# Scores of a head group made key block by key block, P times V in four column tiles, row sums from pair sums

### Which function is being tuned?

```python
Q = (query @ w_q.T + b_q).reshape(Bq, Nq, 16, 32).transpose(0, 2, 1, 3)
K = (key @ w_k.T + b_k).reshape(Bq, -1, 16, 32).transpose(0, 2, 1, 3)
V = (value @ w_v.T + b_v).reshape(Bq, -1, 16, 32).transpose(0, 2, 1, 3)
scores = jnp.einsum('bhqd,bhkd->bhqk', Q, K) / np.sqrt(D_K)
attn = jax.nn.softmax(scores, axis=-1)
ctx = jnp.einsum('bhqk,bhkd->bhqd', attn, V)
...
x = x + jnp.tanh(g_xattn[0]) * (ctx @ w_o.T + b_o)
x = x + jnp.tanh(g_ffn[0]) * ffn(layernorm(x))      # top 2 of 8 experts, SwiGLU
```

### Which lines change?

In a group, step and slot change places for the transposed scores and the exponentials: slot `r` of a group makes key block `r` of its four heads, one head in each step. So one slot leaves key block `r` of four heads, and a slot later P times V takes V alone, 32 columns of a head, in four column tiles that accumulate over the group's four slots in the same bank. The ones beside V, their copies on Pool and the packing DMAs of the products go. Pool adds the exponentials of key blocks 0 and 1, and of 2 and 3, for each head; TensorE multiplies these pair sums by ones in four column tiles, twice in a group, into the bank that the turned maxima also use. ScalarE's two copies out of a group are now one of the products and one of the sums. The turn of the maxima moves from step 1 to step 3 of the group's first slot, their copy to the next slot's step 0; the reciprocals, their spreading, Pool's product and what follows are placed later as well, and so is the previous sequence's work (27 becomes 30, and so on).

```diff
-        v_in = sb("v_in", [P, KB, HALF * HD])
-        v_ones = [sb(f"v_ones_{i}", [P, KB, HALF, 2 * HD]) for i in range(2)]
+        v_half = [sb(f"v_half_{i}", [P, KB, HALF * HD]) for i in range(2)]
-        p_exp = sb("p_exp", [P, 2, 2, KB, S])
-        staged = sb("staged", [P, 2, S])
-        o_pack = sb("o_pack", [P, 2, S])
+        p_exp = sb("p_exp", [P, GH, KB, S])
+        p_sum = sb("p_sum", [P, GH, 2, S])
+        staged_o = sb("staged_o", [P, 2, S])
+        staged_s = sb("staged_s", [P, S])
...
-        PROJECT_AT = [divmod(27 + 4 * t + g, KB) for t in range(TT) for g in range(NG)]
+        PROJECT_AT = [divmod(30 + 4 * t + g, KB) for t in range(TT) for g in range(NG)]
...
+                def stack_sums():
+                    n = h // GH - 2
+                    part = n % 2
+                    sp.wait_ge(sums_staged, NG * b + n + 1)
+                    sp.sem_inc(v_begun, 1)
+                    at_least(sp, recip_done, NG * b + n - 1)
+                    sp.dma_start(sums[:, part, :], staged_s[0:P:HD, :]).then_inc(sums_stacked[part], 16)
...
-                if not first and not tail and h in (0, 2):
-                    sp.wait_ge(st_done, KB * (u - 2))
-                    load_stacks(b, H + h - 4)
+                if not first and not tail and h in (0, 2, 4):
+                    sp.wait_ge(st_done, STEPS * (NG * b + (h - 6) // GH + 1))
+                    load_stacks(b, H + h - 6)
...
-                if h % GH == 0 and group_exists(b, h // GH):
+                if h % GH == 1 and group_exists(b, h // GH):
                     place_m_rows()
-                if h % GH == 0 and group_exists(b, h // GH - 2):
+                if h % GH == 1 and group_exists(b, h // GH - 2):
                     spread_recip()
...
-                        if h % GH == 1 and kb == 3:
+                        if h % GH == 2 and kb == 2:
                             part = n % 2
-                            group_stacked(pool, o_stacked, 32, G)
+                            pool.wait_ge(o_staged, G + 1)
                             pool.wait_ge(recip_spread[part], 16 * groups_of_parity(b, n))
                             at_least(pool, ot_lo_ready, G)
-                            pool.tensor_tensor(o_t[:], o_pack[:, part, :], recip_rows[:, part, :], ALU.mult).then_inc(o_norm_ready, 1)
-                        if h % GH == 3 and kb == 0:
+                            pool.tensor_tensor(o_t[:], staged_o[:, part, :], recip_rows[:, part, :], ALU.mult).then_inc(o_norm_ready, 1)
+                        if h % GH == 3 and kb == 2:
...
+                    if h % 2 == 1 and group_exists(b, (h - 2) // GH):
+                        presum(b, (h - 2) // GH, (h - 2) % GH // 2, kb)
...
+            def presum(b, n, a, j):
+                G = NG * b + n
+                pool.wait_ge(exp_done, STEPS * G + GH * (2 * a + 1) + j + 1)
+                at_least(pool, summed, 2 * (G - 1) + a + 1)
+                pool.sem_inc(group_begun, 1)
+                pool.tensor_tensor(p_sum[:, j, a, :], p_exp[:, j, 2 * a, :], p_exp[:, j, 2 * a + 1, :], ALU.add).then_inc(presummed, 1)
...
+                        if kb == 0:
+                            at_least(act, pv_done, KB * (G - 1) + r + 1)
+                        if r % 2 == 0:
+                            at_least(act, presummed, 2 * GH * (G - 1) + GH * (r // 2) + kb + 1)
+                        act.activation(p_exp[:, kb, r, :], st_ps[:, kb % 2, :], ACT.Exp, scale=SCALE).then_inc(exp_done, 1)
+                    if kb == 3 and h % GH == 2 and group_exists(b, h // GH - 1):
+                        n = h // GH - 1
+                        act.wait_ge(pv_done, KB * (NG * b + n + 1))
+                        at_least(act, o_norm_ready, NG * b + n - 1)
+                        act.activation(staged_o[:, n % 2, :], pv_ps[:], ACT.Copy).then_inc(o_staged, 1)
+                    if kb == 1 and h % GH == 0 and group_exists(b, h // GH - 2):
+                        n = h // GH - 2
+                        act.wait_ge(summed, 2 * (NG * b + n + 1))
+                        at_least(act, sums_stacked[(n - 1) % 2], 16 * groups_of_parity(b, n - 1))
+                        act.activation(staged_s[:], turn_ps[:], ACT.Copy).then_inc(sums_staged, 1)
-                    if kb == 2 and h % GH == 0 and group_exists(b, h // GH):
+                    if kb == 0 and h % GH == 1 and group_exists(b, h // GH):
...
-                    if kb == 3 and h % GH == 2 and group_exists(b, h // GH - 2):
+                    if kb == 1 and h % GH == 3 and group_exists(b, h // GH - 2):
 
                         g = (h // GH - 2) % NG
                         act.wait_ge(o_norm_ready, NG * b + h // GH - 1)
...
-                    if h % GH == 0 and kb == 1 and group_exists(b, h // GH - 2):
+                    if h % GH == 1 and kb == 1 and group_exists(b, h // GH - 2):
...
                         dve.reciprocal(recip[:, part, :], sums[:, part, :]).then_inc(recip_done, 1)
...
-                        hw, w = (h - 2) % H, u - 2
-                        if kb == 0 and hw % GH == 0:
-                            n = (h - 2) // GH
+                        w = u - 2
+                        n, r = divmod(h - 2, GH)
+                        hw, blk = GH * (n % NG) + kb, slice(r * P, r * P + P)
+                        if kb == 0 and r == 0:
                             pe.wait_ge(m_row_placed[n % 2], 16 * groups_of_parity(b, n))
                         at_least(pe, exp_done, KB * w + kb - 1)
                         pe.matmul(st_ps[:, kb % 2, :], kst[0:SK + 1, hw, blk], qst[0:SK + 1, hw, :], start=True, stop=True).then_inc(st_done, 1)
-                    if kb == 1 and h % GH == 0 and group_exists(b, h // GH):
+                    if kb == 3 and h % GH == 0 and group_exists(b, h // GH):
                         n = h // GH
                         pe.wait_ge(max_done, KB * (u + AHEAD))
                         at_least(pe, m_row_ready, NG * b + n)
+                        at_least(pe, sums_staged, NG * b + n - 1)
                         pe.transpose(turn_ps[0:GH * KB, 0:P], m_cols[:, n % 2, :], ident).then_inc(m_turned, 1)
-                    if kb == 3 and h % 2 == 1 and head_exists(b, h - 3):
-                        pair_values(b, h, h - 3, 0)
-                    if kb == 3 and h % 2 == 0 and head_exists(b, h - 4):
-                        pair_values(b, h, h - 4, 2)
+                    if kb == 2 and group_exists(b, (h - 3) // GH):
+                        group_values(b, (h - 3) // GH, (h - 3) % GH)
+                    if kb == 0 and h % GH == 2 and group_exists(b, h // GH - 1):
+                        group_sums(b, h // GH - 1, 0)
+                    if kb == 0 and h % GH == 0 and group_exists(b, h // GH - 2):
+                        group_sums(b, h // GH - 2, 1)
...
-            def pair_values(b, h, h0, kb0):
...
-                for kb in range(kb0, kb0 + 2):
-                    for t in range(2):
-                        last = pe.matmul(pv_ps[2 * HD * t:2 * HD * t + 2 * HD, :], v_ones[half][:, kb, hv + t, :],
-                                         p_exp[:, par, t, kb, :], start=(kb == 0), stop=(kb == KB - 1))
+            def group_values(b, n, r):
...
+                pe.wait_ge(exp_done, STEPS * G + GH * r + GH)
+                for j in range(GH):
+                    cols = slice(HD * (first_head + j), HD * (first_head + j) + HD)
+                    last = pe.matmul(pv_ps[HD * j:HD * j + HD, :], v_half[half][:, r, cols], p_exp[:, j, r, :],
+                                     start=(r == 0), stop=(r == KB - 1))
+                last.then_inc(pv_done, 1)
+
+            def group_sums(b, n, a):
+                G = NG * b + n
+                pe.wait_ge(presummed, 2 * GH * G + GH * (a + 1))
+                if a == 0:
+                    pe.wait_ge(m_row_ready, min(G + 2, NG * B) if isinstance(b, int) else G + 2)
+                for j in range(GH):
+                    last = pe.matmul(turn_ps[HD * j:HD * j + HD, :], ones_f[:, 0:HD], p_sum[:, j, a, :],
+                                     start=(a == 0), stop=(a == 1))
+                last.then_inc(summed, 1)
```

More of the change, by code:

```diff
@@ L430, in attend_and_route @@
         v_begun = sem("v_begun")
-        pair_done = sem("pair_done")
+        pv_done = sem("pv_done")
+        presummed = sem("presummed")
+        summed = sem("summed")
+        sums_staged = sem("sums_staged")
         o_staged = sem("o_staged")
@@ L464, in attend_and_route @@
         stack_loaded = [sem(f"stack_loaded_{g}") for g in range(NG)]
-        v_loaded = sem("v_loaded")
-        v_ready = [sem(f"v_ready_{i}") for i in range(2)]
-        o_stacked = [sem(f"o_stacked_{i}") for i in range(2)]
+        v_loaded = [sem(f"v_loaded_{i}") for i in range(2)]
         sums_stacked = [sem(f"sums_stacked_{i}") for i in range(2)]
@@ L490, in past_first @@
             return not isinstance(b, int) or b >= 2
-        def pairs_before(b, h):
-            return PAIRS * b + h // 2
+        STEPS = GH * KB
```

(87 more changed lines are left out.)

### What does the profiler show before the change?

How to read it: one execution, slowest core, us unless ns; L and a number is a source line. 1 busy time by engine, 2 the same in 40 slices (tenths; PEclk the granted TensorE clock), 3 DMA queues, 4 the chain that set the end, 5 groups by cost and what they waited for, 6 DMA issues and landing times.

```text
span 4606.3 us, 73277 instructions
## 1 busy us (share of the span) xinstructions
PE 4392.1 (95%) x25418; PEld 3405.8 (74%) x25419; DVE 2010.6 (44%) x3935; ACT 1527.2 (33%) x2992; POOL 696.3 (15%) x542
## 2 busy tenths in 40 slices
PE   8999979999999999994999999999999999999999
PEld 7878834444444444442899999999999999999998
DVE  5555446666666666662323223233232232423322
ACT  2222224544444444441323223232232232323222
POOL 0000011222222222222102011102020020200100
PEclk9999979999999999996999999999999999999999
DMA  6666654544454455533212111213122131211111
GB/s 214 197 202 209 199 153 130 152 148 151 149 150 148 139 152 151 151 112 129 91 37 87 27 36 32 82 32 91 27 78 46 27 89 34 87 30 39 27 29 31
DMA packets 266601, 471.39 MB, mean 102 GB/s; under 512 B 47175, under 2 KB 67015, under 8 KB 266568
## 3 DMA queue, kind: packets, MB, share of 16 engines
q1 hardware_dynamic: 223528, 349.86, 25.9%
q0 software_dynamic: 43040, 121.13, 10.1%
HBM read 276.23 MB, written 176.82 MB: 98 GB/s over the span
## 4 chain that ended last, share of the span: by engine, by line
PE 52%; DMA 0%; DVE 0%; issue 0%; SPq 0%; ACT 0%; POOL 0%; ACTq 0%; POOLq 0%; DVEq 0%
PE up_ps L1365 11%; PE up_ps L1367 11%; PE up_ps L1366 11%; PE down_ps L1379 6%; PE down_ps L1381 6%; PE down_ps L1380 6%; PE turn_m_ps L1349 1%; DMA rows<-pad 0%; DMA xg<-rows 0%; DMA ident_m<-in_ident_dram 0%; POOL out_dram L1205 0%; DVE up_lo L1307 0%; ACT L1247 0%; ACT up_hi L1247 0%; SPq L1168 0%
## 5 line engine op out<-in xcount | busy, mean ns | idle before, releaser
L1365 PE MATMUL up_ps<-xt_hi,up_hi 128*128 128x256 f32 x4416 | 1237.4, 280 | 5.5 <-DVE up_lo L1307 5.5
L1367 PE MATMUL up_ps<-xt_lo,up_hi 128*128 128x256 f32 x4416 | 1233.0, 279 | 0.0
L1366 PE MATMUL up_ps<-xt_hi,up_lo 128*128 128x256 f32 x4416 | 1232.7, 279 | 0.0
L795 DVE TENSOR_REDUCE m_cols<-smax_ps 128x1 f32<-128x512 f32 x1024 | 671.9, 682 | 498.5 <-PE smax_ps L946 496.2
L1365 PEld LDWEIGHTS up_ps<-xt_hi,up_hi 128*128 128x128 f32 x4416 | 829.5, 188 | 9.1 <-issue 5.9
L1367 PEld LDWEIGHTS up_ps<-xt_lo,up_hi 128*128 128x128 f32 x4416 | 830.9, 188 | 0.0
L1366 PEld LDWEIGHTS up_ps<-xt_hi,up_lo 128*128 128x128 f32 x4416 | 826.7, 187 | 3.2
L722 ACT ACTIVATE p_exp<-st_ps 128x512 f32<-128x512 f32 x1024 | 593.0, 598 | 705.3 <-PE st_ps L954 694.4
L1326 DVE TENSOR_TENSOR h_raw<-gated_half,up_ps 128x256 f32<-128x256 f32 x552 | 232.2, 421 | 1119.3 <-ACT gated_half L1266 1119.2
L946 PE MATMUL smax_ps<-kst,qst 96*128 96x512 f32 x1024 | 477.8, 467 | 79.0 <-DVE m_cols L795 67.5
L1266 ACT ACTIVATE gated_half<-up_ps 128x256 f32<-128x256 f32 x552 | 211.5, 383 | 946.0 <-PE up_ps L1367 944.9
(11 more groups left out here) (176 smaller groups left out, 5095.3 us busy)
## 6 DMA issues: line engine op xcount, KB each, us to landing
xg<-rows SPq DMA_DIRECT2D x70, 512.0 KB, 4.0
qst<-q_parts SPq DMA_DIRECT2D x128, 256.0 KB, 3.9
kst<-k_parts SPq DMA_DIRECT2D x128, 256.0 KB, 3.8
up_raw<-in_w_dram POOLq DMA_DIRECT2D x32, 1024.0 KB, 7.0
ctx_raw<-in_ctx_t_dram SPq DMA_DIRECT2D x16, 1024.0 KB, 6.8
x_tok<-in_x_dram SPq DMA_DIRECT2D x16, 1024.0 KB, 9.3
k_parts<-kst_hi SPq DMA_DIRECT2D x64, 256.0 KB, 6.2
k_parts<-kst_lo SPq DMA_DIRECT2D x64, 256.0 KB, 5.8
```

What stands on the lines that cost most here:

```text
L795: dve.tensor_reduce(m_cols[:, n % 2, KB * j + kb:KB * j + kb + 1], smax_ps[:, kb % 2, :], AX_X, ALU.max).then_inc(max_done, 1)
L1365: pe.matmul(out, up_hi[:, w, k, cols], xt_hi[:, k, :], start=(k == 0), stop=False)
L1366: pe.matmul(out, up_lo[:, w, k, cols], xt_hi[:, k, :], start=False, stop=False)
L1367: last = pe.matmul(out, up_hi[:, w, k, cols], xt_lo[:, k, :], start=False, stop=(k == KT - 1))
```

### What were the times without the change?

| | |
|---|---|
| median of 3 runs | 4611.73 us (4606.91 to 4616.03) |
| profiled execution, its time / its span | 4608.01 us / 4606.3 us |
| busy over the span: TensorE, VectorE, ScalarE, Pool | 95%, 44%, 33%, 15% |
| from 1000 to 1500 us, inside the attention stage: TensorE, VectorE, ScalarE, Pool busy | 469.46, 318.48, 241.36, 116.19 us of 500 |
| mean granted clock of TensorE in that stretch | 0.98 |
| from 1000 to 1800 us: Pool's product with the reciprocals, waiting for DMAs | 520.4 us before 34 of them |

### Did it help?

Change in run time: +2.7%.

The kernel after takes 4735.8 us (median of 4 runs, 4732.96 to 4737.31) beside 4609.99 us for the kernel before: a ratio of 1.0271, 95% interval 1.0253 to 1.0288. It is 126 us slower.

The account below looks back on a forecast made before the run. TensorE was taken to hold the path in the attention stage (busy 469 of 500 us). Terms of -86 us (-223 and +137), -45 us and +40 us summed to -91 us: 4521 us, range 4435 to 4610.

Parts of the forecast that it names:

- The step that failed: Attention stage, Pool: its 512 pair sums were said to fit its idle time, with no cost given in the sum.
- The late row of maxima: Attention stage: column maxima turned two steps later but needed at the same step; 1.3 us waiting in half of 64 groups, +40 us.
- The gain: Attention stage, TensorE: P times V shorter by 0.87 us in 256 slots, -223 us; added sums +137 us; together -86 us.
- a smoother alternation with the maxima: Attention stage: shorter TensorE blocks let the maxima run beside them more evenly over 1024 steps, about -45 us, an estimate.
- The rival named for slower: Reciprocal chain, starting four steps later: if every group waits 3 us, +190 us, about 4670 us; slower was given 0.13.

### Why was the prediction wrong?

**The main cause.** A gain of about 90 us was forecast (4521 us); the kernel took 126 us more than before. It became slower because Pool's 512 pair sums (additions of two blocks of exponentials) hold up VectorE's small operations, and TensorE then waits behind VectorE: 164.4 us in the attention stage, where it was 67.5 us before. Without the pair sums, with as many matmuls on TensorE and two of four key blocks left out of the row sums, that wait was 57.4 us and the kernel took 4595.0 us instead of 4735.8 us, 141 us less, which is more than the whole loss of 126 us. The same amount of Pool additions put alone into the kernel before cost it 115 us (4728.5 instead of 4613.1 us), though part of that was Pool's own lateness. That the pair sums came late themselves cost little: in the kernel after TensorE waited 2.9 us for them, and 2.3 us for the exponentials that wait for them.

**The step that failed** is the sentence that the 512 pair sums of Pool fit its idle time, by which they were counted as costing nothing. They did fit it: Pool was busy for 287 of 500 us. But free time on an engine isn't free of effect on another one. An addition of Pool takes 1.28 us; an operation of VectorE on two inputs from SBUF (4 or 32 columns, 0.15 to 0.19 us alone), or a cast to the slot numbers, that meets one stands until it ends, 0.85 to 1.30 us on average. In the kernel after nine operations of a sequence do so, and whichever was held up ended 0.02 to 0.06 us after an operation of Pool. The Trainium skill says this in "SBUF — State Buffer", section "Who interferes with whom": a VectorE instruction with two SBUF inputs contends with a GpSimd (Pool) instruction that reads SBUF, and what they contend for is an exclusive lock. The trace agrees: 1.298 us instead of 0.158 us for one and the same operation with and without the additions. The same section of the Trainium skill says that reductions never contend on trn2; here the reductions inside the same chain stayed at 0.186 us under Pool's additions, and the row maxima, which are reductions from PSUM, at 0.685 us. So the large work of VectorE was not touched in the kernel after, and busy shares hardly show the loss (VectorE 326 of 500 us instead of 318): it sits in the nine tiny operations, in serial chains (routing mask, routing slots, the norm's moments) that stand ahead of the next maximum in VectorE's order. Each chain then outlasts the two banks of scores, and TensorE stops, for up to 6.27 us at once.

The warning was in the trace of the kernel before. Two neighbouring operations of the mask's chain there were held up, the first while Pool made its product's remainder, the second while it copied V:

```profile
1254.06 1.03 DVE L888 TENSOR_TENSOR rt<-rt,r 128x32 f32<-128x32 f32 x1
...
1255.13 0.94 DVE L889 TENSOR_TENSOR rt<-rt,cst 128x32 f32<-128x32 f32 x1
1256.11 0.19 DVE L890 TENSOR_REDUCE r<-rt 128x4 f32<-128x32 f32 x1
1256.33 0.19 DVE L891 TENSOR_TENSOR rt<-rt,r 128x32 f32<-128x32 f32 x1
```

One form, 1.03 us and 0.19 us: a spread that large in an operation of fixed size asks for what ran beside it.

**The stops cost twice.** After a wait of 6.27 us TensorE came back at half speed. The windows view after, 1207 to 1212 us and 1212 to 1216 us:

```profile
1207.00:1212.00 5.00, 4.80 (x14) 1.97 (x15) 2.25 (x5) 1.57 (x3) 0.00 (x0) 0.50 0.01 2
1212.00:1216.00 4.00, 3.93 (x32) 1.93 (x30) 3.53 (x8) 2.40 (x5) 1.77 (x2) 1.00 0.77 199
```

The granted clock was 0.50 (1.2 GHz) and then 1.00 (2.4 GHz). A P times V in the first stretch took 1.94 us instead of 1.07, which eats the whole gain of that slot. Of the 256 such blocks 54 took over 1.3 times the shortest one, 16 before the change. The forecast priced every block at the full clock; from 1000 to 1500 us the mean granted clock was 0.89 instead of 0.98.

**The late row of maxima** (the maxima of a group, turned and placed by a DMA as a row of the queries) was forecast at +40 us, from a turn two steps later with the same deadline. TensorE waited 49.5 us for it, and 54 us came back when the loads were issued behind it (4682.0 instead of 4735.8 us). The sign and about the size were right. The median landing was shorter than counted (2.2 us instead of 3.4), but in the wait of 3.16 us at 1242 us the row was ready 1.2 us before SyncE had issued the last load of the group's first slot, and then took 4.2 us from issue to use among those loads. So the order of SyncE's queue made the wait, and not only the fewer steps.

**The gain** was forecast at 223 us for P times V less 137 us for the sums, 86 us, and 45 us for a smoother alternation with the maxima, 131 us together. At the full clock each block took the 1.07 us that it was given. Added up over the trace, P times V took 517 us before; P times V and the sums took 469 us after, with the slowed blocks among them, so that 48 us were left of the 86. With both disturbances taken away (no pair sums, loads behind the row) they took 432 us, a gain of 85 us, and the kernel stands 73 us below the kernel before (4539.8 against 4613.1 us, one run, with two key blocks left out of the row sums). TensorE waits 49.4 us for VectorE there instead of 67.5, and 38.8 us for the loads that were moved back. So the 86 us came out, and the 45 us, an estimate, did not come out in full; how the rest divides was not measured.

**The rival named for slower**, a late chain of reciprocals with 3 us of waiting in every group, was the wrong one: in one group of the trace it was 10.6 us instead of 9.1 from their store to Pool's product, but ScalarE waited for that product for only 3.0 us in 800, and TensorE 0.2 us in the stage for what Pool makes of it, 22.2 us before.

### What carries over to other kernels?

Before work is moved to Pool because Pool is idle, look at what VectorE does at that time: short operations on two SBUF inputs in a serial chain can each grow to the length of one Pool instruction, and busy shares don't show it; groups by form, with one form at two very different durations, do. A wait of TensorE is to be priced with the slow clock behind it. And a small DMA with a deadline is to be issued ahead of the large loads of the same queue, with a look at when the issuing engine is free to do so.

### What did the runs show of the hardware that was not expected?

- Casts of 4 columns were held up like operations on two inputs: 1.186 us with Pool's additions, 0.170 us without.
- Operations with one input from PSUM and one from SBUF were not: in the chain of the mask the subtraction from the logits in PSUM (`rt<-work_ps,r`) took 0.191 us with Pool's additions and 0.192 us without.
- An operation on one 128 by 512 tensor in SBUF and two columns of scalars, the norm itself, was held up too where it met Pool: with the additions alone put into the kernel before it took 1.078 us on average, and 0.541 us before and in the kernel after.
